# DeepFM scoring with gathered embeddings: pair groups of one or two at the end of the last but one tile

### What is the reference?

```python
lin = bias + x_num @ w_num + lin_cat[fid, x_cat].sum(axis=1)
vn = x_num[:, :, None] * v_num[None, :, :]
vc = v_cat[fid, x_cat]                        # 1024 x 26 x 64
v = concatenate([vn, vc], axis=1)
sum_v = v.sum(axis=1)
interactions = 0.5 * (sum_v * sum_v - (v * v).sum(axis=1)).sum(axis=1, keepdims=True)
deep_in = concatenate([x_num, vc.reshape(1024, -1)], axis=1)   # 13 + 26*64
h = relu(deep_in @ W1 + b1)                   # 1024 wide
h = relu(h @ W2 + b2)                         # 512 wide
h = relu(h @ W3 + b3)                         # 256 wide
return lin + interactions + h @ Wo + bo
```

### What does the change do?

Tile 6 leaves the set FINE. Its groups are then those of tiles 0 to 5: pairs 10 and 11 together, then pair 12 alone, and the end of its layer 1 takes the other branch of layer1_end. Its gathers keep their order, since fields 24 and 25 are not gathered by GpSimd in that tile, but pairs 10 and 11 now wait for one common semaphore count instead of one each. Tile 7 keeps its groups; the buffer that each of its groups uses alternates from the other one.

```diff
@@ -29,7 +29,7 @@
 BLOCKS = [list(range(2 * g, min(2 * g + 2, KB))) for g in range(GROUPS)]
 
 
-FINE = range(TILES - 2, TILES)
+FINE = range(TILES - 1, TILES)
 FINE_BLOCKS = BLOCKS[:GROUPS - 2] + [[KB - 1]] + [[k] for k in BLOCKS[GROUPS - 2]]
 SPLIT_GROUP = GROUPS - 2
 EARLY = 10
```

### What did one profiled run look like?

One profiled execution on the slowest core, in us unless ns is written; L12 is line 12 of the kernel. 1 busy time (PEld: TensorE's weight loads), 2 busy tenths in 40 slices (PEclk: granted clock), 3 DMA queues, 4 the chain that ended last, 5 costly groups with the idle time before them and its releaser, 6 DMA issues. The chain is left out here.

```text
span 276.2 us, 4628 instructions
## 1 busy us (share of the span) xinstructions
PE 243.0 (88%) x1168; PEld 192.3 (70%) x1168; DVE 124.4 (45%) x299; ACT 87.9 (32%) x163; POOL 193.4 (70%) x211
## 2 busy tenths in 40 slices
PE   0097759999999988999799989999799999999895
PEld 0054437788788866888488867887588887888684
DVE  2866644737741704245241714245142544255553
ACT  3799964523120402213030402213030222213151
POOL 4777777777777777777777777777777777777300
PEclk9999995999999999999999999999899999999999
DMA  6888896444234332334234332433333322332300
GB/s 186 258 264 278 263 280 174 27 53 85 33 25 35 30 31 26 29 27 39 28 27 33 35 28 27 32 27 35 30 28 30 29 24 27 29 26 27 22 0 2
DMA packets 13027, 18.56 MB, mean 67 GB/s; under 512 B 5301, under 2 KB 6713, under 8 KB 13001
## 3 DMA queue, kind: packets, MB, share of 16 engines
q0 software_dynamic: 6496, 6.77, 28.6%
q10 hardware_dynamic: 3312, 7.90, 8.4%
q1 hardware_dynamic: 3192, 3.60, 4.5%
HBM read 18.25 MB, written 0.00 MB: 66 GB/s over the span
## 5 line engine op out<-in xcount | busy, mean ns | idle before, releaser
L329 POOL DMA_INDIRECT emb<-in_table,rows x203 | 192.6, 949 | 64.3 <-issue 61.6
L374 PE MATMUL acc<-w_hi,x_hi 128*128 128x512 f32 x208 | 90.5, 435 | 4.1 <-ACT x_hi L626 4.1
L374 PE MATMUL acc<-w_lo,x_hi 128*128 128x512 f32 x208 | 84.9, 408 | 0.0
L382 PE MATMUL acc<-w_hi,x_lo 128*128 128x512 f32 x208 | 68.2, 405 | 0.0
L626 ACT ACTIVATE x_hi<-xT 128x256 fp32r<-128x256 f32 (+1 forms) x58 | 20.8, 359 | 140.7 <-PE xT L356 118.0
L821 DVE TENSOR_TENSOR x_lo<-xT,x_hi 128x256 fp32r<-128x256 f32 (+1 forms) x58 | 22.8, 394 | 91.1 <-ACT x_hi L626 90.9
L374 PEld LDWEIGHTS acc<-w_hi,x_hi 128*128 128x128 f32 x208 | 40.6, 195 | 15.8 <-ACT x_hi L626 8.0
L382 PEld LDWEIGHTS acc<-w_hi,x_lo 128*128 128x128 f32 x208 | 40.3, 195 | 10.1
L374 PEld LDWEIGHTS acc<-w_lo,x_hi 128*128 128x128 f32 x208 | 40.9, 197 | 6.3
L356 PE MATMUL xT<-ident,emb 128*128 128x128 f32 x104 | 22.2, 286 | 25.6 <-DMA emb<-in_table,rows 25.6
L356 PEld LDWEIGHTS xT<-ident,emb 128*128 128x128 f32 x104 | 13.6, 144 | 35.5 <-DMA emb<-in_table,rows 18.1
(11 more groups left out here) (105 smaller groups left out, 220.8 us busy)
## 6 DMA issues: line engine op xcount, KB each, us to landing
raw<-in_W ACTq DMA_DIRECT2D x15, 512.0 KB, 5.0
emb_early<-in_table SPq DMA_DIRECT2D x256, 0.3 KB
raw<-in_table SPq DMA_DIRECT2D x256, 0.3 KB
emb<-in_table,rows POOLq DMA_INDIRECT x203, 3.3
raw<-in_table ACTq DMA_DIRECT2D x128, 0.3 KB
raw<-in_W SPq DMA_DIRECT2D x3, 512.0 KB, 6.6
emb<-in_w_num SPq DMA_DIRECT2D x1, 504.8 KB, 4.2
raw<-in_v_num SPq DMA_DIRECT2D x1, 416.0 KB
```

The lines of the kernel that those rows point to most:

```text
L329: pool.indirect_dma_start(emb[p][:, f * ROW:(f + 1) * ROW], None, table, bass.IndirectOffsetOnAxis(ap=rows[p][:, f:f + 1], axis=0),).then_ ...
L374: pe.matmul(acc[p][h][:, :], x_hi[slot(t, p, g)][:, n * P:(n + 1) * P], w[:, k, h * BANK:(h + 1) * BANK], start=False, stop=False)
L382: mm = pe.matmul(acc[p][h][:, :], x_lo[slot(t, p, g)][:, n * P:(n + 1) * P], w1_hi[:, k, h * BANK:(h + 1) * BANK], start=False, stop=ends ...
```

### What were the times without the change?

| what | value |
|---|---|
| median of 3 runs | 278.28 us (277.98 to 278.35) |
| profiled execution | 278.02 us, span 276.2 us |
| TensorE matmul busy | 243.0 us (88%) |
| GpSimd busy | 193.4 us (70%), 203 gathers of 949 ns |
| VectorE, ScalarE busy | 124.4 us, 87.9 us |
| layer 1 turns (L356) | 104 transposes, 25.6 us idle before them, for gathers |

### Did it help?

The kernel needs nearly the same time, 0.15% less.

The changed kernel takes 277.88 us (median, 277.58 to 278.42) against 278.39 us (277.95 to 278.95) for the kernel before. The ratio is 0.9985, with a 95% interval of 0.9979 to 0.9991: a gain of 0.42 us (0.0015 x 278.39), between 0.25 and 0.58 us (the medians alone lie 0.51 us apart). It is small, but it is there.

What follows compares the result with a forecast made beforehand. The gathers were taken to set the end, only just. A new 1.0 us wait in tile 6, less TensorE's 0.90 us in hand at the last pair, added 0.1 us to 278.28: 278.4 us, range 278.0 to 278.9.

Steps and rivals of the forecast that it cites:

- its sign: Whole kernel: the end moves by +0.1 us, to 278.4 us; faster by over 0.2% given 0.05, within 0.2% 0.82, slower 0.13.
- That the gathers set the start of the last pair: Tile 7's last pair: TensorE waits 0.74 us for the last gather, which sets the end with TensorE 0.90 us in hand.
- A new wait of TensorE in tile 6: Tile 6's sixth turn, now pairs 10 and 11, needs that tile's last gather and starts at 228.65: 1.0 us wait.
- That this wait costs about 0.1 us: At the last pair: TensorE comes 1.0 us later, 0.90 us of it the wait already there, so the end moves +0.1 us.
- the tail, taken as unchanged: After the last pair's start: the forecast gave no term for any change there, so size none.
- The rival, a fall of the clock at the new wait: Tile 6: the new wait lowers the granted clock, losing 1.7 us, kernel 280.1 us; no own chance, slower overall 0.13.

### Why was the prediction wrong in its sign and right about the wait?

**The main cause of the gain is the last store, not the grouping.** Before, a load of 8 KB of instructions started 0.44 us after the store of the result was issued, ahead of the store's packets, and the store landed in 1.8 us. The change leaves VectorE's program one instruction shorter, the load comes at 1.2 to 1.5 us, behind the packets, and the store lands in 1.4 us; from the store's issue to the end it is 1.85 us instead of 2.2. Two runs show that VectorE's length decides it, and the groups do not. The changed kernel with one idle VectorE instruction put in had its load back at 0.46 us and took 277.89 us against 277.96 us for the kernel before: no gain (ratio 1.0000, 0.9991 to 1.0009). The kernel before, groups of one and all, with one VectorE instruction taken out (a copy of row numbers, which GpSimd then reads at their source) had its load at 1.44 us, the landing in 1.5 us, and took 277.46 us: ratio 0.9981 (0.9972 to 0.9990), so 0.10 to 0.28% faster. The change itself gave 0.9985 (0.9979 to 0.9991), and 0.35 us of 278.39 us is 0.13%, inside both intervals. In all eight traces of seven kernels the load is early (0.44 to 0.46 us) where VectorE has 416 instructions and late (1.17 to 1.46 us) where it has 415, whatever the groups and whatever ScalarE's count.

**That the gathers set the start of the last pair: right, and more so than forecast.** The forecast had TensorE 0.90 us ahead of the gathers at the last pair in the kernel before, and after the change 0.1 us behind them. In the changed kernel the last turn starts 3.42 us after its gather was issued, 3.50 before, and 0.18 us later than TensorE alone would have allowed. With the extra VectorE instruction in the changed kernel the trace names that wait: 0.17 us.

**A new wait of TensorE in tile 6: right in kind, too small in size.** With pairs 10 and 11 of tile 6 turned as one group, ahead of pair 12, TensorE was to wait there for tile 6's last gather. Forecast 1.0 us, measured 1.54 us idle. The forecast took TensorE's position from one trace, in which it was late. From the turn that had waited for tile 5's gathers to the time when it could have taken the sixth turn of tile 6, TensorE needed 30.34 us there (197.30 to 227.64) and 29.41 us in the trace after (197.95 to 227.36, which is two matmuls of 0.23 us behind the pair shown at 226.89): 0.93 us less. The granted clock in the 4 us from 197.50 on, behind tile 5's wait, was 0.58 in the first, so part of the time at 1.2 and not at 2.4 GHz, and 1.00 in the second. The gather landed 0.2 us sooner than reckoned (229.06 - 225.75 = 3.31 instead of 3.50 us), so the turn came 1.0 + 0.93 - 0.2 = 1.7 us late, of which 1.54 us show as idle.

**That this wait costs about 0.1 us: not told apart from nothing.** The same wait put alone into the kernel before was 1.45 us long, and the kernel took 277.94 us against 277.86 us (ratio 1.0000, 0.9991 to 1.0009, so within 0.25 us of no change). In the five traces of kernels with such a wait the last turn started 0.05 to 0.33 us later than TensorE alone would have allowed, so the gathers set it and the 0.1 us is not seen. The reason why even the longer wait fits is that it is counted from tile 6's last gather. From that turn to the natural start of the last one TensorE needs 32.5 us (229.06 to 261.55, which is 0.23 us after the matmul at 261.32). GpSimd issues tile 7's last gather 32.56 us after tile 6's (225.75 to 258.31). The two match within 0.1 us, and with a last landing that takes 3.42 us instead of 3.31 TensorE is left 0.18 us ahead. By this reckoning, which no run here tried, one more pair of work for TensorE behind that wait would show in the time.

**The step that failed is the tail, taken as unchanged.** The forecast summed the new wait (1.0 us) less TensorE's lead at the last pair (0.90 us) and ended there. It had no term for what follows, and held that nothing showed a gain. The computation behind it did stay the same, at 12.8 us to the end of y. The store did not: from its issue to the end it took 1.85 us instead of 2.2 us, and these 0.35 us outweigh the 0.1 us which the forecast summed. The page before, with its eight groups of DMA issues, does not list the store; its 1.8 us, and the load that went ahead of it, show only when one asks for the DMA traffic in those two microseconds.

**The rival, a fall of the clock at the new wait, did not come.** The granted clock was 1.00 from 226 to 238 us in the trace after, with the 1.54 us wait in it. The price that the forecast gave such a fall, 1.7 us, was too high as well: between the two traces, with and without the fall behind tile 5's wait, TensorE lost 0.93 us in all, in part because at the full clock it waited 0.37 us for ScalarE in the same stretch (at 200.15 us).

**Loads of instructions beside the kernel's own work.** The trace after lists 17 loads of 8 KB under q14 and 9 of 16 KB under q8. "Runtime: NRT & Kernel Launch" of the Trainium skill, in its section on instruction fetch mechanics, says that each engine's sequencer drives its own DMA queue to fetch the next block of its program while it executes the current one, and that crossing a block is "mostly hidden". The traces agree that such loads go on beside the kernel's own transfers. At the very end they disagree with hidden: there the early load goes with 0.35 us. What the other loads of the span cost was not tried. "DMA: Bandwidth & Descriptors" of the Trainium skill, in its section on queues, rings and completion order, says that each DMA engine holds rings of many queues and takes turns between them, and that row 14 is the runtime's own. The trace agrees in that the load is listed under q14, and the store under q1; that an engine takes turns is not to be seen in it.

**What stays open.** That VectorE's own load is the one that moves is inferred from the two runs with one instruction more or less and from the counts, as the trace does not name the engine of a load. What calls for the later load, at 1.17 to 1.46 us, was not tried. Nor is it shown how the early load holds up the store: the store's packets start 0.87 us after its issue and end at 1.07 us in the traces of before and after alike, and only the completion of one part is late.

### What carries over to other kernels?

When a change of some tenths of a microsecond comes out with the wrong sign, cut both traces at shared events (last gather, last turn, last result, end) before looking for a cause in the code that was changed: here every stage with the changed work was equal to within the spread, and the difference sat in the last two microseconds. An edit that makes an engine's program longer or shorter can also shift the place of a load of instructions, so a difference of 0.1 to 0.2% should be tried against the same kernel with one idle instruction more. And a wait of an engine that is ahead can be had for nothing only as far as the engine's lead in every execution reaches, not in the one that was profiled.

### What did the runs show of the hardware?

**A store of 4 KB lands 0.3 to 0.4 us later when a load of instructions comes just ahead of it.** The landings of the store's 16 parts, in us after its issue, as the trace records them:

```
kernel before                            1.302 ... 1.476 1.489 1.791
changed, one VectorE instruction more    1.305 ... 1.434 1.438 1.843
changed kernel                           1.275 ... 1.383 1.402 1.433
before, one VectorE instruction less     1.272 ... 1.445 1.459 1.472
```

With the load ahead of it, one of 16 parts is 0.30 to 0.41 us behind the rest (1.791 - 1.489, 1.843 - 1.438), and the span ends only after all 16. The other two traces with the early load show it too, by 0.29 and 0.34 us. The load's packet and the store's need not overlap in time: in the kernel before with the early wait alone the load's packet had ended at 0.78 us, the store's first packet started at 0.87 us, and the last part still landed at 1.79 us.

**The gathers of one kernel end up to 1 us apart.** Two traces of the same changed kernel have the last gather at 258.31 and 257.27 us, with no pause of GpSimd longer than 0.32 us after the first 40 us. Most of the difference arises early: it is 0.07 us at the 21st gather (29.61 against 29.53), 0.88 at the 77th (100.50 against 99.62) and 1.04 at the last. Two gathers of the first trace, at 50.9 and 52.4 us, had the next one start 1.52 and 1.67 us later instead of 1.25; none after the first took over 1.35 us in the second. This 1.04 us is more than twice the effect of the change, and these two executions took 278.19 and 277.14 us, which is 1.05 us apart.

**The same wait does not always bring the clock down.** At the end of tile 5 TensorE waited 1.87 us in one trace and 1.91 in another; the granted clock from 197.50 to 201.50 us was 0.58 in the first and 1.00 in the second. Of all eight traces, two show the fall there (0.58, after 1.87 and 1.92 us) and six do not (1.00, after 1.64 to 2.01 us). Since TensorE was ahead of the gathers again by the last pair, the time of the kernel did not follow it: the shortest median, 277.46 us, belongs to a kernel whose trace has the fall.
